# A state-space and mixture-of-experts block: new order for the fill and the first turn, identity matmuls in TensorE's waits, and the last expert in two chunks

## Chip, cores and metric

The kernel runs on one core of a Trainium2 chip. The metric is the device time of one execution in microseconds (us): the median of the runs, beside one execution that the hardware profiler recorded.

## What is computed

The input is 32 images of 16x16 positions with 64 channels, so 32 x 256 tokens. The reference, cut to what matters:

```python
x = x + conv(ln(x))
def conv(x):
    xbcdt = u @ W_in
    dt = softplus(xbcdt[..., 160:] + dt_bias)
    V_scaled = V * (dt * A)[..., None]
    KV = einsum('bls,blhp->bhsp', B_ssm, V_scaled)
    y = einsum('bls,bhsp->blhp', C_ssm, KV) + V * D
    y = (y - mean) / sqrt(var + 1e-5) * ln_gamma + ln_beta
    return y @ W_out
x = x + ffn(ln(x))
def ffn(x):
    top_w, top_i = top_k(x @ Wg + bg, 2)
    w_dense = scatter(softmax(top_w), top_i)
    out = 0
    for e in range(8):
        h = gelu(x @ W1[e] + b1[e])
        out = out + w_dense[:, e:e+1] * (h @ W2[e] + b2[e])
```

## The kernel before

The tokens are cut into eight groups of four images (1,024 tokens, eight tiles of 128). Each group passes two halves of work. The mixing half: layer norm (`stats_in`, `centre_in`, `scale_in`, `low_half` on VectorE, a reciprocal root `scales_in` on GpSimd); eight transposes on TensorE (`transposes`, L681); the projection to V, B and dt in three parts (`vbd_of`, L728); softplus on ScalarE and `steps`, `scale_v` on VectorE; the state KV (`kv_of`, L749 or L754) and two small products (`kg_of` L762, `rg_of` L778); `add_constant` and `low_rg` on VectorE, which bring that product to SBUF as `rg` and its low half; the output y (`y_of`, L794), its squares on ScalarE (`squares`, L560), a reciprocal root on GpSimd and the sum into x1 (`finish_first_mix` for group 0 on VectorE, `finish_mix` for the others on GpSimd). The expert half: a second layer norm (`ffn_stats`, `ffn_centre`, `ffn_scale`, `ffn_split`), eight transposes (`flip`, L808), router logits (`logits_of`, L850), the two best experts (`top_two`, `gate_weights`), the gates through DRAM and back as 16 broadcast loads on SP's queue (L322, L330), and for each of eight experts two first products (`first_products`, L823), two GELUs (`gelu`, L594), a second product (`second_product`, L837), a weighing (`weigh`, L1234) and a sum (`add_expert`, L277). The sum is transposed back (`flip_sum`, L873), x1 is added (`add_x`, L1243) and 256 KB are stored.

Each engine has its own list of instructions in program order, written out by hand, and semaphores are what ties them together. `fill()` on each engine holds the mixing half of groups 0 to 2 in part and the router of group 0; then `turn(g)` for g = 0 to 7 runs the eight experts of group g, one per step p, with the mixing half of later groups laid between the steps. `BEHIND` = 2: the second product of expert e stands two steps behind its first products.

PSUM has eight banks. Banks 2, 3 and 0, 1 take the first products, 4 and 5 the second products, 6 and 7 (`shared`) everything else once the fill is over. The f32 operands of the projection, the router and the state are split into a high and a low 16-bit half; `FULL_K` = 3 says that groups 0 to 2 take `kv_of` with whole f32 operands and later groups with the split halves:

```python
if g < FULL_K:
    ins = pe.matmul(kv_p(g)[:, 32 * b:32 * b + D_STATE], v[g % 2][:, cols],
                    bd[g % 2][:, t, 0:D_STATE], start=(t == 0), stop=True,
                    skip_group_check=True)
    continue
for a, w in ((v_hi[g % 2], b_hi), (v_hi[g % 2], b_lo), (v_lo, b_hi)):
```

## Time and profile before

| what | value |
|---|---|
| runs | 319.7 us median of 3 (318.37 to 321.48) |
| the profiled execution | 320.04 us |
| its span, first to last instruction | 318.2 us |
| mean granted clock of TensorE over the span | 0.971 |
| TensorE busy | 288.0 us (91%) |
| VectorE busy | 227.5 us (72%) |
| ScalarE busy | 213.6 us (67%) |
| GpSimd busy | 153.2 us (48%) |

The span leaves out 1.8 us of the execution's own time that lie before its first and behind its last instruction. The first product of turn 0 starts at 50.63 us in the span and that of turn 1 at 84.59 us, so the fill takes some 50 us, a turn some 34 us. A line as L823 is a line of the kernel; PE is TensorE, PEld its weight loads, DVE VectorE, ACT ScalarE, POOL GpSimd and SP the queue of DMA issues.

### The profile page before, as it was taken

The numbers are of one execution on the slowest core, as the hardware profiler recorded it, in microseconds if no ns is written. First come the engines' busy times: TensorE is split into PE (matmuls) and PEld (weight loads), VectorE is DVE, ScalarE is ACT, GpSimd is POOL, SyncE is SP. The second block draws the span as 40 slices with busy tenths as digits, with TensorE's granted clock in tenths as the row PEclk, the third lists the DMA queues.
The fourth block names the chain that finished last, engine by engine and source line by source line (L and its number), as shares of the span: only waits on it lengthen the run. The fifth ranks groups of instructions, "written<-read, shape, count | busy, mean of one in ns | idle before, by whom it ended". The sixth has DMA issues, their size and how long they took to land.

```text
span 318.2 us, 6243 instructions
## 1 busy us (share of the span) xinstructions
PE 288.0 (91%) x2092; PEld 126.0 (40%) x2092; DVE 227.5 (72%) x714; ACT 213.6 (67%) x418; POOL 153.2 (48%) x125
## 2 busy tenths in 40 slices
PE   0588749999999999999999999999999999899992
PEld 0577735533343334333443344342434223232330
DVE  4786688399959896998789896887767475921324
ACT  1345249797769777987778787976667666567550
POOL 5240700746783199607980598237802680432070
PEclk9999678799999999999999999999999999999999
DMA  3980000191271017201460136211810062128011
GB/s 83 211 187 2 1 0 3 33 210 27 62 175 36 2 54 173 79 0 40 106 153 9 35 104 134 33 34 45 195 32 27 26 175 79 34 65 195 11 33 33
DMA packets 48047, 23.35 MB, mean 73 GB/s; under 512 B 6912, under 2 KB 47504, under 8 KB 48016
## 3 DMA queue, kind: packets, MB, share of 16 engines
q1 hardware_dynamic: 47136, 22.92, 29.9%
q8 instruction: 16, 0.26, 0.3%
q10 hardware_dynamic: 880, 0.05, 0.2%
q14 instruction: 15, 0.12, 0.1%
HBM read 20.59 MB, written 2.36 MB: 72 GB/s over the span
## 4 chain that ended last, share of the span: by engine, by line
PE 73%; ACT 11%; DVE 8%; issue 5%; DMA 1%; POOL 1%; DVEq 0%; ACTq 0%; POOLq 0%
PE bank L837 31%; PE bank L823 23%; ACT h L594 4%; PE bank L728 4%; PE bank L794 3%; PE bank L749 3%; PE bank L762 2%; ACT L524 2%; ACT sq L560 2%; PE bank L808 1%; PE bank L778 1%; DVE hw L1221 1%; DVE wd L1224 1%; ACT L528 1%; PE bank L754 1%
## 5 line engine op out<-in xcount | busy, mean ns | idle before, releaser
L594 ACT ACTIVATE h<-bank,b_c 128x1024 f32<-128x1024 f32 x128 | 136.2, 1113 | 42.5 <-PE bank L823 41.9
L837 PE MATMUL bank<-h,w_s 128*64 128x512 f32 x512 | 123.5, 604 | 0.0
L1234 DVE SCALAR_TENSOR_TENSOR wy<-bank,b_c,gb 128x512 f32<-128x512 f32 x64 | 47.6, 747 | 45.3 <-PE bank L837 45.2
L823 PE MATMUL bank<-xt,w_hi 64*128 64x512 f16 x512 | 77.6, 382 | 1.4 <-ACT h L594 1.0
L277 POOL TENSOR_TENSOR acc<-acc,wy 128x512 f32<-128x512 f32 x46 | 65.8, 1430 | 14.3 <-DVE wy L1234 11.8
L837 PEld LDWEIGHTS bank<-h,w_s 128*64 128x64 f32 x512 | 31.2, 136 | 52.9 <-issue 50.8
L277 POOL TENSOR_TENSOR acc<-wy 128x512 f32<-128x512 f32 x8 | 10.1, 1268 | 86.8 <-PE bank L873 82.1
L823 PE MATMUL bank<-xt,w_lo 64*128 64x512 f16 x256 | 48.8, 378 | 0.0
L823 PEld LDWEIGHTS bank<-xt,w_hi 64*128 64x128 f16 x512 | 19.4, 95 | 45.0 <-ACT h L594 19.8
L961 DVE BATCH_NORM_STATS2 st<-x 128x6 f32<-128x64 f32 x128 | 17.7, 211 | 19.5 <-POOL x L411 15.6
L400 POOL TENSOR_TENSOR rstd_y<-veps_y,neg_half 128x8 f32<-128x8 f32 x8 | 13.2, 1644 | 29.1 <-DVE veps_y L1178 28.7
L823 PEld LDWEIGHTS bank<-xt,w_lo 64*128 64x128 f16 x256 | 12.6, 95 | 15.4 <-issue 0.6
L387 POOL TENSOR_TENSOR x<-x,bw 128x512 f32<-128x512 f32 x8 | 14.5, 1814 | 8.3 <-ACT bw L479 8.3
L374 POOL TENSOR_TENSOR rstd<-veps,neg_half 128x8 f32<-128x8 f32 x8 | 14.4, 1798 | 6.8 <-DVE veps L975 5.8
L560 ACT ACTIVATE sq<-bank 128x128 f32<-128x128 f32 x64 | 17.1, 280 | 0.6 <-PE bank L794 0.3
L395 POOL TENSOR_TENSOR rstd<-veps,neg_half 128x8 f32<-128x8 f32 x8 | 13.6, 1697 | 6.8 <-DVE veps L975 6.8
L508 ACT ACTIVATE v<-bank 128x384 f32<-128x384 f32 (+1 forms) x24 | 11.0, 460 | 8.1 <-PE bank L728 7.8
L498 ACT COPY ut<-bank 128x1024 f16<-128x1024 f16 x8 | 8.1, 1017 | 12.0 <-PE bank L681 12.0
L794 PE MATMUL bank<-rg,ut 128*128 128x192 bf16 x64 | 15.3, 279 | 0.3 <-DVE rg_lo L1158 0.3
L681 PE MATMUL bank<-ident,us 128*128 128x128 f16 x64 | 6.2, 255 | 10.1 <-DVE us L1064 10.1
L794 PE MATMUL bank<-rg_lo,ut 128*128 128x192 f16 x64 | 15.0, 273 | 0.0
L728 PE MATMUL bank<-vbd_hi,ut 128*128 128x152 f16 x64 | 13.3, 272 | 1.2 <-ACT ut L498 1.1
(129 smaller groups left out, 424.5 us busy)
## 6 DMA issues: line engine op xcount, KB each, us to landing
gb<-gates_dram SPq DMA_DIRECT2D x128, 128.0 KB, 4.8
out_dram<-out_s SPq DMA_DIRECT2D x8, 256.0 KB, 2.3
w<-in_L_ffn_W_dram SPq DMA_DIRECT2D x2, 512.0 KB, 6.2
x<-in_x_dram SPq DMA_DIRECT2D x2, 256.0 KB, 3.3
x<-in_x_dram SPq DMA_DIRECT2D x1, 512.0 KB, 4.0
w_s<-in_L_ffn_W_dram SPq DMA_DIRECT2D x1, 512.0 KB, 7.2
gates_dram<-wdt SPq DMA_DIRECT2D x8, 32.0 KB, 1.8
w_vbd<-in_L_conv_W_in_dram SPq DMA_DIRECT2D x2, 36.0 KB, 2.9
```

Of the source, the lines that this page charges most:

```text
L277: eng.tensor_tensor(acc[:, :], first[:, :], wy[e % WBUFS][:, :], ALU.add).then_inc(S["acc_added"], 1)
L374: pool.tensor_tensor(rstd[:, :], veps[:, :], neg_half[:, :], ALU.pow).then_inc(S["rstd_ready"], 1)
L387: pool.tensor_tensor(xg, xg, bw[:, :].unsqueeze(1).to_broadcast([P, TILES, C]), ALU.add).then_inc(S["xbw_ready"], 1)
L395: pool.tensor_tensor(rstd2[:, :], veps2[:, :], neg_half[:, :], ALU.pow).then_inc(S["rstd2_ready"], 1)
L560: ins = act.activation(sq[:, j, :], yo_p(g, b)[:, j * RG:j * RG + D_INNER], ACT.Square, accum_out=ssq[:, t:t + 1])
L594: act.activation(h32[c % BUFS][:, :], z_p[c % 2][:, :], ACT.Gelu, bias=b1_c[:, c:c + 1], scale=1.0 / WSCALE).then_inc(S["h_ready"], 1)
L728: ins = pe.matmul(vbd_p(g, part)[:, t - t0, :], ut[g % 3][:, t * P:(t + 1) * P], w[:, :], start=(t == t0 and w is vbd_hi), stop=True, skip ...
L794: ins = pe.matmul(yo_p(g, b)[:, j * RG:(j + 1) * RG], ut[g % 3][:, t * P:(t + 1) * P], w[:, b * RG:(b + 1) * RG], start=(j == 0 and w is r ...
L823: ins = pe.matmul(z_p[c % 2][:, k * HALF:(k + 1) * HALF], w[rows, c * P:(c + 1) * P], xt[g % 2][rows, part * HALF:(part + 1) * HALF], star ...
L837: ins = pe.matmul(y_p[e % 2][k * C:(k + 1) * C, :], w2_s[:, c, :], h32[c % BUFS][:, k * HALF:(k + 1) * HALF], start=(c == HALVES * e), sto ...
L961: ins = dve.bn_stats(s[:, t, :], src[:, t * C:(t + 1) * C])
L1234: dve.scalar_tensor_tensor(out=wy[e % WBUFS][:, :], in0=y_p[e % 2], scalar=b2_c[:, e:e + 1], in1=gb[e][:, :], op0=ALU.add, op1=ALU.mult).t ...
```

## The change

Four things are done at once.

1. TensorE gets 199 matmuls of the 16-bit identity with itself (128x128, `keep_busy`) at ten places of the fill, into banks that nothing reads at that time: 44 ahead of the first transposes, 18 behind them, 20, 10, 4, 5 and 10 around `kv_of(0)` to `vbd_of(1)`, 34 ahead of `kv_of(1)`, 30 ahead of `flip(0)` and 24 ahead of `logits_of(0)`.
2. The fill has another order. `FULL_K` is (1, 2): group 0 takes the split `kv_of`, so VectorE does `split_b(0)` and the low half of V. `flip(0)` goes to bank 3 and stands ahead of `rg_of(1)`. On VectorE `scale_in(2)` moves behind `low_rg(0)`, `stats_in(3)` and `add_constant(1)` move behind `ffn_split(0)`. On GpSimd `scales_in(2)` moves ahead of `add_bw(0)` and `scales_in(3)` to the end of the fill. ScalarE loads group 2's projection ahead of `copy_kg(1)`. `transposes(3)` leaves the fill.
3. Turn 0 has an order of its own on three engines (`first_turn`): the same work, each piece at another step, with `transposes(3)` in step 0, `y_of(2)` in steps 5 and 6, and the gates of group 1 flipped at the end of step 7; ScalarE copies them at the start of turn 1.
4. At the end the second product, the weighing, the sum, the transposes, the addition of x1 and the store of the last expert are done in two chunks of 256 columns, into two banks and two stores.

```diff
-        FILL_V, FILL_Y, FULL_K = 3, 2, 3
+        FILL_V, FILL_Y, FULL_K = 3, 2, (1, 2)
...
+        def flip_p(g):
+            return (bank(3) if g == 0 else shared[1]).bitcast(F16)
...
+            def keep_busy(times, to):
+                for _ in range(times):
+                    pe.matmul(to[:, 0:P], ident16[:, :], ident16[:, :], start=True, stop=True)
...
             def fill():
+                keep_busy(44, bank(6))
                 transposes(0)
+                keep_busy(18, bank(6))
                 for part in range(3):
                     vbd_of(0, part)
                 prepare_weights()
                 transposes(1)
+                keep_busy(20, bank(6))
                 prepare_rg_const()
                 prepare_bw()
+                keep_busy(10, bank(6))
                 kv_of(0)
+                keep_busy(4, bank(4))
                 kg_of(0)
+                keep_busy(5, bank(4))
                 rg_of(0)
                 for part in range(3):
                     vbd_of(1, part)
+                keep_busy(10, bank(4))
...
+                keep_busy(34, bank(1))
                 kv_of(1)
...
+                pe.wait_ge(S["om_ready"], 1)
+                keep_busy(30, bank(4))
+                flip(0)
                 rg_of(1)
-                flip(0)
+                keep_busy(24, bank(4))
...
+                split_b(0)
                 finish_weights()
...
-                stats_in(3)
                 inner_variance(0)
...
                 ffn_stats(0)
                 ffn_centre(0)
-                add_constant(1)
-                centre_in(3)
+                split_router_weights()
                 ffn_scale(0)
                 ffn_split(0)
+                step_inputs(2)
+                stats_in(3)
+                add_constant(1)
                 low_rg(1)
-                step_inputs(2)
-                split_router_weights()
+                centre_in(3)
                 scale_in(3)
                 low_half(3)
                 top_two(0)
...
+            def last_second_product():
+                g, e = GROUPS - 1, EXPERTS - 1
+                pe.wait_ge(S["h_ready"], UNITS * GROUPS)
+                pe.wait_ge(S["wy_ready"], EXPERTS * g + e - 1)
+                for part in range(2):
+                    for c in range(HALVES * e, HALVES * (e + 1)):
+                        for k in range(2):
+                            ins = pe.matmul(last_y[part][k * C:(k + 1) * C, 0:CHUNK], w2_s[:, c, :],
+                                            h32[c % BUFS][:, k * HALF + part * CHUNK:k * HALF + (part + 1) * CHUNK],
...
-                    for e in range(EXPERTS - BEHIND - 1, EXPERTS):
+                    for e in range(EXPERTS - BEHIND - 1, EXPERTS - 1):
                         weigh(g, e)
-                    for e in range(EXPERTS - LATE, EXPERTS):
-                        add_expert(dve, g, e)
-                    add_x(g)
+                    add_expert(dve, g, EXPERTS - 2)
+                    for part in range(2):
+                        weigh_last(part)
+                        add_last(part)
+                    for part in range(2):
+                        add_last_x(part)
```

How the instructions stand is shown at three places. The first is VectorE in the middle of the fill, around the second layer norm of group 0 (`xf` is the normed input of the experts, `xs` its split, `rg` the state product of group 1). Before:

```order
L983 SCALAR_TENSOR_TENSOR xc2<-msum2,x1 128x512 [waits msum2_ready]
L1150 TENSOR_TENSOR rg<-bank,rg_const 128x768 [waits rg_psum,y_psum]
L983 SCALAR_TENSOR_TENSOR xc<-msum,x1 128x512 [waits u_ready,msum_ready]
L990 TENSOR_TENSOR xf<-xc2,rstd2 128x512 [waits rstd2_ready,xc2_ready]
L1139 CAST xs<-xf 128x512 [waits xf_ready]
L1141 TENSOR_TENSOR xs<-xf,xs 128x512 [waits xs_hi]
L1158 TENSOR_TENSOR rg_lo<-rg 128x768 [waits rg_sum]
L1076 TENSOR_TENSOR zdt<-bd0,dt_b 128x64 [waits vbd_sbuf]
```

In the changed kernel, from the row behind `xf` on:

```order
L1267 CAST xs<-xf 128x512 [waits xf_ready]
L1269 TENSOR_TENSOR xs<-xf,xs 128x512 [waits xs_hi]
L1204 TENSOR_TENSOR zdt<-bd0,dt_b 128x64 [waits vbd_sbuf]
L1210 SCALAR_TENSOR_TENSOR zneg<-zdt 128x64 [waits ez_ready,z_ready]
L1212 TENSOR_SCALAR zmax<-zdt 128x64
L1089 BN_STATS st<-x1 128x6 x8
L1092 TENSOR_TENSOR mdiff<-st 128x8 [waits stats_ready]
L1093 SCALAR_TENSOR_TENSOR m2<-st 128x8
L1095 TENSOR_TENSOR msum<-st 128x8
L1097 SCALAR_TENSOR_TENSOR mq<-mdiff 128x8 [waits mdiff_ready]
L1103 SCALAR_TENSOR_TENSOR veps<-m2,mq 128x8 [waits rstd_ready,mq_ready,m2_ready]
L1278 TENSOR_TENSOR rg<-bank,rg_const 128x768 [waits rg_psum,y_psum]
```

`rg` stood ahead of `xf` and now stands behind `xs`, the step inputs of group 2 and the moments of group 3.

The second place is TensorE in the same stage: the last row of group 2's projection, `rg_of(1)`, `flip(0)` and the first row of the logits. Before:

```order
L728 MATMUL bank<-vbd_lo,ut2 128x152
L778 MATMUL bank<-kg,wc_t 128x192 [waits om_ready,kg_sbuf]
L778 MATMUL bank<-kg,wc_t 128x192 x3
L808 MATMUL bank<-ident16,xs 128x128 [waits rg_sum,xs_ready]
L808 MATMUL bank<-ident16,xs 128x128 x7
L850 MATMUL bank<-wg_hi,xt0 128x2x8 [waits xt_sbuf,w_split]
```

In the changed kernel, from `kg_of(1)` on:

```order
L812 MATMUL bank<-jw,kvt 128x192 [waits kvt_sbuf]
L958 MATMUL bank<-ident16 128x128 [waits om_ready]
L958 MATMUL bank<-ident16 128x128 x29
L860 MATMUL bank<-ident16,xs 128x128 [waits om_ready,xs_ready]
L860 MATMUL bank<-ident16,xs 128x128 x7
L828 MATMUL bank<-kg,wc_t 128x192 [waits om_ready,kg_sbuf]
L828 MATMUL bank<-kg,wc_t 128x192 x3
L958 MATMUL bank<-ident16 128x128 x24
L904 MATMUL bank<-wg_hi,xt0 128x2x8 [waits rg_sum,xt_sbuf,w_split]
```

The transposes of `xs` no longer stand behind `rg_of(1)`, and 30 and 24 identity matmuls stand in front of the transposes and of the logits.

The third place is VectorE at the end of the program, from the weighing of expert 5 of the last group on. Before:

```order
L1234 SCALAR_TENSOR_TENSOR wy1<-bank,b2_c,gb5 128x512 [waits acc_added,gb_loaded5,mm2_done]
L1234 SCALAR_TENSOR_TENSOR wy2<-bank,b2_c,gb6 128x512 [waits acc_added,gb_loaded6,mm2_done]
L1234 SCALAR_TENSOR_TENSOR wy3<-bank,b2_c,gb7 128x512 [waits acc_added,gb_loaded7,mm2_done]
L277 TENSOR_TENSOR acc<-acc,wy2 128x512 [waits acc_added,wy_ready]
L277 TENSOR_TENSOR acc<-acc,wy3 128x512 [waits acc_added,wy_ready]
L1243 TENSOR_TENSOR out_s<-bank,x1 128x512 [waits out_done,flipped]
```

In the changed kernel:

```order
L1362 SCALAR_TENSOR_TENSOR wy1<-bank,b2_c,gb5 128x512 [waits acc_added,gb_loaded5,mm2_done]
L1362 SCALAR_TENSOR_TENSOR wy2<-bank,b2_c,gb6 128x512 [waits acc_added,gb_loaded6,mm2_done]
L287 TENSOR_TENSOR acc<-acc,wy2 128x512 [waits acc_added,wy_ready]
L1383 SCALAR_TENSOR_TENSOR wy3<-bank,b2_c,gb7 128x256 [waits acc_added,gb_loaded7,mm2_done]
L1392 TENSOR_TENSOR acc<-acc,wy3 128x256 [waits acc_added,wy_ready]
L1383 SCALAR_TENSOR_TENSOR wy3<-bank,b2_c,gb7 128x256 [waits acc_added,gb_loaded7,mm2_done]
L1392 TENSOR_TENSOR acc<-acc,wy3 128x256 [waits acc_added,wy_ready]
L1403 TENSOR_TENSOR out_s<-bank,x1 128x2x2x64 [waits out_done,flipped]
L1403 TENSOR_TENSOR out_s<-bank,x1 128x2x2x64 [waits flipped]
```

The sum of expert 6 moved ahead of the weighing of expert 7, which became two halves with their sums between them.

## Rows read from the trace of the kernel before

**Rows 1.** The page's 40 slices of the span: TensorE's busy tenths and granted clock.

```profile
PE   0588749999999999999999999999999999899992
...
PEclk9999678799999999999999999999999999999999
```

**Rows 2.** Busy time by stretch; columns: stretch, length, five engines, granted clock, DMA.

```profile
10.10:30.10 20.00, 17.90 (x102) 15.09 (x103) 16.03 (x57) 10.07 (x37) 3.99 (x3) 1.00 0.65 133
43.80:50.60 6.80, 4.94 (x48) 4.34 (x48) 6.43 (x39) 5.00 (x20) 0.00 (x0) 0.50 0.00 0
57.40:60.80 3.40, 3.14 (x16) 1.62 (x18) 0.97 (x8) 1.20 (x5) 2.31 (x2) 0.50 0.04 10
```

**Rows 3.** TensorE's waits from 0 to 50.6 us, the two longest behind the first.

```profile
PE bank L808 <- DVE xs L1141: 3.5, 1, 3.5
PE bank L749 <- DVE v L1111: 2.8, 1, 2.8
```

**Rows 4.** TensorE's timeline: start, length, line, operation, idle time before it.

```profile
10.15 1.01 PE L681 MATMUL bank<-ident,us 128*128 128x128 f16 x8 [10.15 <-DVE us L1064]
...
30.11 0.62 PE L681 MATMUL bank<-ident,us 128*128 128x128 f16 x8
...
50.63 0.60 PE L823 MATMUL bank<-xt,w_hi 64*128 64x512 f16 x4
...
55.46 1.89 PE L749 MATMUL bank<-bd,v 128*128 128x16 f32 x16
...
84.59 0.61 PE L823 MATMUL bank<-xt,w_hi 64*128 64x512 f16 x4
```

**Rows 5.** The chain that ended last: start, length, what; kv of groups 0 and 3.

```profile
18.75 3.35 PE bank L749 x16
...
90.33 0.69 PE bank L754 x24
```

**Rows 6.** VectorE's timeline, fill and end of turn 0.

```profile
17.00 1.22 DVE L1111 TENSOR_TENSOR v<-v,da 128x1024 f32<-128x1024 f32 x1
...
26.56 0.96 DVE L1158 TENSOR_TENSOR rg_lo<-rg 128x768 f16<-128x768 f32 x1
...
28.14 0.23 DVE L1076 TENSOR_TENSOR zdt<-bd,dt_b 128x64 f32<-128x64 f32 x1
...
30.29 0.17 DVE L975 SCALAR_TENSOR_TENSOR veps<-m,mq 128x8 f32<-128x8 f32 x1
...
34.06 0.69 DVE L1171 TENSOR_TENSOR x<-x,om 128x512 f32<-128x512 f32 x1
...
41.07 0.96 DVE L1150 TENSOR_TENSOR rg<-bank,rg_const 128x768 f32<-128x768 f32 x1 [3.78 <-PE bank L778]
...
42.54 0.68 DVE L990 TENSOR_TENSOR xf<-xc,rstd 128x512 f32<-128x512 f32 x1
...
43.72 0.69 DVE L1141 TENSOR_TENSOR xs<-xf,xs 128x512 f16<-128x512 f32 x1
...
84.08 2.17 DVE L1118 TENSOR_TENSOR v_lo<-v 128x1024 f16<-128x1024 f32 x1
```

**Rows 7.** GpSimd's timeline: the reciprocal root that the first xf waits for.

```profile
36.77 2.03 POOL L395 TENSOR_TENSOR rstd<-veps,neg_half 128x8 f32<-128x8 f32 x1 [0.62 <-DVE veps L975]
```

**Rows 8.** ScalarE's timeline: the first GELU.

```profile
52.13 2.14 ACT L594 ACTIVATE h<-bank,b_c 128x1024 f32<-128x1024 f32 x2
```

**Rows 9.** All engines' timeline at the end of the program.

```profile
306.47 5.37 PE L837 MATMUL bank<-h,w_s 128*64 128x512 f32 x24
...
310.17 0.75 DVE L1234 SCALAR_TENSOR_TENSOR wy<-bank,b_c,gb 128x512 f32<-128x512 f32 x1 [0.97 <-PE bank L837]
...
311.89 0.75 DVE L1234 SCALAR_TENSOR_TENSOR wy<-bank,b_c,gb 128x512 f32<-128x512 f32 x1 [0.97 <-PE bank L837]
312.55 1.48 DVE L277 TENSOR_TENSOR acc<-acc,wy 128x512 f32<-128x512 f32 x2
...
314.78 0.69 DVE L1243 TENSOR_TENSOR out_s<-bank,x 128x512 f32<-128x512 f32 x1 [0.75 <-PE bank L873]
```

More of the change, by code:

```diff
@@ L502, in copy_vbd @@
                 act.wait_ge(S["vbd_psum"], 3 * g + part + 1)
[L503 to L504 removed]
+                if part == 0 and g > FILL_V + 1:
+                    act.wait_ge(S["b_split"], splits(g - 2))
                 if part == 0 and g > 1:
@@ L617, in fill @@
                 copy_kvt(1)
-                copy_vbd(2, 0)
+                for part in range(3):
+                    copy_vbd(2, part)
                 copy_kg(1)
-                copy_vbd(2, 1)
-                copy_vbd(2, 2)
                 high_w1(1)
+                softplus(2)
                 flip_out(0)
-                softplus(2)
                 gelu_tables()
@@ L627, in fill, with first_turn @@
                     squares(1, b)
-                copy_ut(3)
-                tanh_of(0)
+            def first_turn():
+                for p in range(EXPERTS):
+                    if p == 3:
+                        copy_vbd(3, 1)
+                    if p == 4:
+                        copy_vbd(3, 2)
+                    if p == 6:
+                        squares(2, 1)
+                    if p == 7:
+                        squares(2, 3)
+                    gelu(0, HALVES * p)
+                    if p == 5:
+                        squares(2, 0)
+                        flip_out(1)
+                    if p == 7:
+                        tanh_of(1)
+                    gelu(0, HALVES * p + 1)
+                    if p == 0:
+                        copy_ut(3)
+                        tanh_of(0)
+                    if p == 1:
+                        copy_vbd(3, 0)
+                        copy_wdt(0)
+                    if p == 2:
+                        copy_kvt(2)
+                    if p == 3:
+                        copy_kg(2)
+                    if p == 4:
+                        softplus_tables()
+                        softplus(3)
+                        gelu_tables()
+                    if p == 6:
+                        squares(2, 2)
             def turn(g):
                 a, b, c, d = g + 1, g + 2, g + 3, g + 4
+                if g == 0:
+                    first_turn()
+                    return
+                if g == 1:
+                    copy_wdt(1)
                 for p in range(EXPERTS):
-                    if p == 0 and g > 0 and has(c):
+                    if p == 0 and has(c):
                         copy_ut(c)
@@ L653, in turn @@
                     gelu(g, HALVES * p + 1)
-                    if p == 1 and g == 0:
-                        copy_wdt(0)
                     if p == 0 and has(c):
@@ L904, in fill, with first_turn @@
                     y_of(1, b)
-                transposes(3)
                 pe.wait_ge(prep_act, PREP_B1_S)
                 pe.wait_ge(S["vbd_sbuf"], 3 * FILL_V)
+            def first_turn():
+                for p in range(EXPERTS):
+                    first_products(0, p, True)
+                    if p == 0:
+                        transposes(3)
+                    if p == 1:
+                        vbd_of(3, 0)
+                        flip_gates(0)
+                    if p == 2:
+                        kv_of(2)
+                    if p == 3:
+                        kg_of(2)
+                    if p == 4:
+                        pe.wait_ge(S["vbd_sbuf"], 3 * FILL_V + 3)
+                        rg_of(2)
+                    if p == 5:
+                        y_of(2, 0)
+                        flip(1)
+                    if p == 6:
+                        y_of(2, 2)
+                        logits_of(1)
+                    if p >= BEHIND:
+                        second_product(0, p - BEHIND)
+                    if p == 2:
+                        vbd_of(3, 1)
+                    if p == 3:
+                        vbd_of(3, 2)
+                    if p == 5:
+                        y_of(2, 1)
+                    if p == 6:
+                        y_of(2, 3)
+                    if p == 7:
+                        transposes(4)
+                        flip_gates(1)
             def turn(g):
                 a, b, c, d = g + 1, g + 2, g + 3, g + 4
+                if g == 0:
+                    first_turn()
+                    return
                 for p in range(EXPERTS):
-                    first_products(g, p, g == 0)
-                    if p == 1 and g == 0:
-                        pe.wait_ge(S["vbd_sbuf"], 3 * FILL_V + 2)
-                        flip_gates(0)
+                    first_products(g, p, False)
                     if p == 0 and has(c):
@@ L945, in turn @@
                 if g == GROUPS - 1:
-                    for e in range(EXPERTS - BEHIND, EXPERTS):
+                    for e in range(EXPERTS - BEHIND, EXPERTS - 1):
                         second_product(g, e)
-                    flip_sum(g)
+                    last_second_product()
+                    last_flip_sum()
             fill()
@@ L1290, in fill, with first_turn @@
                 low_w1(1)
+            def first_turn():
+                dve.wait_ge(b2_loaded, 32)
+                inner_variance(1)
+                for p in range(2, EXPERTS):
+                    if p >= 3:
+                        weigh(0, p - 3)
+                    if p == 2:
+                        ffn_stats(1)
+                        ffn_centre(1)
+                    if p == 3:
+                        ffn_scale(1)
+                        ffn_split(1)
+                    if p == 4:
+                        step_inputs(3)
+                        add_constant(2)
+                        low_rg(2)
+                    if p == 5:
+                        split_b(3)
+                        stats_in(4)
+                        steps(3)
+                    if p == 6:
+                        centre_in(4)
+                        scale_in(4)
+                        top_two(1)
+                    if p == 7:
+                        gate_weights(1)
+                        scale_v(3)
             def turn(g):
```

105 lines of the change are left out of this document (76 added, 29 removed).

## The prediction

> **What bounds the kernel now.** I read the stretches of the span first, then TensorE's waits in the fill, then the timelines of the engines that end those waits, and the last engine steps at the end. From turn 1 on TensorE is busy in nine tenths or more of nearly every slice [rows 1], and the change leaves those turns as they are; what can move is the time to the first product of turn 0 (50.63), turn 0 itself (to 84.59, so 33.96 us) [rows 4], and the end behind the last product. In the fill TensorE waits 10.1 us for the first normed tokens [rows 4], 3.5 for the split xs of group 0 and 2.8 for the scaled V of group 1 [rows 3]. What it does between runs mostly at the lower of its two levels, 1.2 GHz. The slices show 6 to 8 tenths in slices five to eight and full clock before that [rows 1], and the stretch to 30.1 says 1.00 [rows 2]. There the record says more than it knows: eight transposes of 128 columns took 1.01 us at 10.15 and 0.62 at 30.11 [rows 4], so one costs 0.111 us in the first case and (1.01 - 0.62) / 7 = 0.056 in the second. TensorE was at half clock from 10 to 30 us with 17.90 us of work, from 43.8 to 50.6 with 4.94 (clock 0.50), and again inside turn 0 from 57.4 to 60.8 with 3.14 (0.50) [rows 2].
>
> **The change, step by step.** I follow group 0 through the fill; every number is a time in the span.
>
> *To kv of group 0.* Before, it ended at 18.75 + 3.35 = 22.10 [rows 5]. The 44 identities take 44 x 0.111 = 4.9 us at the low clock and lie in the first wait of 10.1; I take their delay as 0 (bound: 0.5). If the clock is up when the tokens come, the transposes save 0.4 and the 16 projection matmuls of 152 columns 16 x 0.065 = 1.05; ScalarE's copies trail them, so I take 1.0 for both. Then V is scaled at 16.0 to 17.2 instead of 17.00 to 18.22 [rows 6]. The split form adds on VectorE two small casts, which fall into its wait for softplus, and the low half of V. That low half took 2.17 beside GpSimd's work at 84.08; the like pass over 768 columns took 0.96, so 1.28 for 1,024 [rows 6]. GpSimd is idle here, so I take 1.25 (range 1.2 to 2.2): 18.45. The 24 small matmuls took 0.69 in group 3 [rows 5]: kv ends at 19.2, 2.9 earlier.
>
> *To the state product in SBUF (`rg_lo`).* Before 26.56 + 0.96 = 27.52 [rows 6]. Now VectorE's own list is the bound: behind the low half of V stand the moments of group 2 (zdt to veps of group 3's stage, 28.14 to 30.46, is 2.32 with 0.5 of step inputs, so 1.8), a 512-column pass (0.69) and a 1,024-column pass (1.22) [rows 6]: 22.15. Then rg and rg_lo, 0.96 each. GpSimd's `add_bw(0)` now falls beside rg_lo; how long that holds VectorE lies between 0 and 2.17 - 1.28 = 0.9, and I take 0.4. 24.45, 3.1 earlier. The 4, 5 and 10 identities cost 0.056 each, 1.1 in all, behind ScalarE's copies and VectorE's list.
>
> *To x1.* 34.06 + 0.69 - 27.52 = 7.23 before [rows 6], mostly ScalarE's squares and GpSimd's root, which the clock does not touch; 0.3 off for the faster first image: 31.4.
>
> *To xs.* From x1 to the root on GpSimd took 36.77 + 2.03 - 34.75 = 4.05 [rows 7], from xf to xs 43.72 + 0.69 - 42.54 = 1.87 [rows 6]. Between them VectorE had waited 3.78 for `rg_of(1)` [rows 6], because rg stood ahead of xf in its list; now it stands behind. xs is ready at 31.4 + 4.05 + 1.87 = 37.3 instead of 44.41. TensorE must be free then: kv of group 1 starts at about 30.1 and takes 1.89 at the high clock [rows 4], the projection 1.05, kg about 0.5, and 30 x 0.056 = 1.7: 35.3. So the wait of 3.5 shrinks to 2 and nothing stands late.
>
> *To the first product.* What is late next is rg of group 1: behind xs VectorE has step inputs and moments, 2.32, then rg and rg_lo, 1.92: 41.6 with a wait or two. On TensorE the transposes, `rg_of(1)`, 24 x 0.056 = 1.35 of identities and the logits end near 40.4. Then y of group 1, 16 matmuls of 192 columns at 0.084: 1.35. First product at 43.0, 7.6 earlier.
>
> *Turn 0.* The same work, plus eight transposes, 0.6. The stretch at half clock (3.14 us of work, so 1.6 lost) may not come back; group 2 keeps its f32 kv, in whose company it came, so I count half, -0.8. The first GELU came 1.50 behind the first product [rows 4, 8]; now it waits for the squares of group 1, some 1.9 behind: +0.4. `top_two(0)` stands behind rg_lo and group 3's scaling, so the gates leave for DRAM some 1.2 later within the turn; the first weighing then ends 2 us ahead of the second product that waits for it (estimate), so 0, and up to 4 if it does not. Sum +0.2 (bounds -1.6 and +4): 34.1, turn 1 at 77.1, 7.5 earlier. Moving the flip of group 1's gates to the end of step 7 delays their loads by one step; they are wanted some 12 us later.
>
> *The end.* Before, the last weighing began at 311.89 and x1 was added at 315.47 [rows 9]. Now the sum of expert 6 follows its weighing at once, at 310.17 + 0.79 = 310.96 (1.48 for two sums is 0.79 from one to the next), and the first chunk's weighing starts at 311.6. A half-width pass lies between half of 0.75 and all of it; I take 0.45, and 0.42 for a sum. Weigh 311.6, sum 312.1, weigh 312.45, sum 312.95 to 313.4, transposes 0.5, x1 by 314.3: 1.2 earlier (0.5 to 1.9). The second products of the chunks end near 312, ahead of that. The last store is half as large; I count nothing for that.
>
> Sum against the profiled execution: 320.04 - 7.5 - 1.2 = 311.3. The median of the runs lies 0.3 lower: 311.0.
>
> **The rivals.**
>
> *The clock stays down in the middle of the fill.* The identities only pay if they raise it; if not, they stand in front of work. With 34 + 30 + 24 of them between 27 and 46 us at 0.111 instead of 0.056 they cost 4.8 more, kv of group 1 1.8, projection and y 2.4: TensorE becomes the bound, and the first product comes between 46 and 49.5. For it: the waits are longer than the identities in places (2 us ahead of xs), and the small-column kv did not hold the clock at 57.4. Against it: the identities are of the shape that ran at 0.056. Total 314 to 317.5, I say 315. The Trainium skill, "TensorE: Matmul & The Clock Gate", Part 1, advises to count the ramp as under 1% of a typical span, by which the identities could give back under 3.2 us; that also lands at 315 or so. The trace does not bear it out: 26 us of the work in rows 2 was done at the low clock.
>
> *Turn 0 gives it back.* The gates come later against a turn that starts earlier, and ScalarE's list now holds copies that wait for TensorE ahead of GELUs. If the first weighing decides, from 2 us of lateness on, turn 0 grows by up to 4: 315. Against: even in the half-clock stretch of turn 0 TensorE worked 3.14 of 3.40 us [rows 2], so before it waited little.
>
> *Slower.* The clock does not rise before turn 0 at all. Then 199 x 0.111 = 22 us of identities stand in the fill. Its three long waits hold 16.4 [rows 3, 4], of which 10.1 lie at the start, where only 44 stand: the 155 others, 17.2 us, meet 6.3 of waiting and the about 6 us that the new order frees. The first product comes near 52 and turn 0 is longer by the transposes and late gates, 2 us; less 1.2 at the end: 322.5. It decides from the point where the identities run over the waits in more places than the new order frees. [...] Against it: they are issued as plain matmuls, and the transposes at 30.11 ran at the high level behind a run of y matmuls.
>
> *More.* Turn 0 loses its half-clock stretch and its waits whole: 307.5.
>
> **How the numbers follow.** Forecast 0.58 (own range 308.5 to 314), clock down in the middle 0.17, turn 0 gives back 0.12, slower 0.05, more 0.08. The range of 306.5 to 316.5 takes in the first case with its bounds, the last, and most of the second and third. About 1% (3.2 us, down to 316.5) is what a measurement of this kernel can tell from no change. Faster: 0.58 + 0.08 and most of the 0.29: 0.87. Within 1%: 0.09. Slower: 0.04.
>
> **What would show it.** Right: eight transposes near 0.6 us from the first group on; VectorE's wait for rg of group 1 gone and xs near 37; the first product near 43 and turn 1's near 77; the later turns as long as before; x1 added about 3 us behind the last GELU's products. Wrong: transposes of 1.0 us in the fill, identities that end later than what the next matmul waits for, a second product of turn 0 that waits for a weighing, or an end as long as before.

## The result and the profile after

The changed kernel takes 316.26 us (median of 13 runs, 314.79 to 317.01) against 319.7 us before (13 runs): ratio 0.9881 (95% interval 0.9862 to 0.9901). The gain is 3.4 us; 8.7 were forecast. The profiled execution took 316.5 us with a span of 314.7 us, 3.54 and 3.5 less than before. All times below are in the span, except medians and ratios. One execution of `e14` (316.59 us) was over 1.5% slower than the fastest of that kernel and is left out of its time and ratio below.

Up to turn 0 the profile came out as forecast, but for a clock of 0.51 from 20 to 23 us. VectorE's timeline of the changed kernel (start, length, line, operation, idle time before it), against [rows 6]:

```profile
17.03 1.22 DVE L1246 TENSOR_TENSOR v_lo<-v 128x1024 f16<-128x1024 f32 x1
...
23.50 0.96 DVE L1286 TENSOR_TENSOR rg_lo<-rg 128x768 f16<-128x768 f32 x1
...
30.69 0.69 DVE L1299 TENSOR_TENSOR x<-x,om 128x512 f32<-128x512 f32 x1
...
36.67 0.69 DVE L1269 TENSOR_TENSOR xs<-xf,xs 128x512 f16<-128x512 f32 x1
...
39.52 0.96 DVE L1278 TENSOR_TENSOR rg<-bank,rg_const 128x768 f32<-128x768 f32 x1
```

The state product is in SBUF at 24.46, x1 at 31.38, xs at 37.36, and the 3.78 us of waiting ahead of rg of group 1 are gone. TensorE's timeline, against [rows 4], with the first products of turns 0 and 1 and the place between them where the time went:

```profile
9.95 0.62 PE L731 MATMUL bank<-ident,us 128*128 128x128 f16 x8
...
43.00 0.61 PE L875 MATMUL bank<-xt,w_hi 64*128 64x512 f16 x4
...
64.53 0.38 PE L875 MATMUL bank<-xt,w_lo 64*128 64x512 f16 x2
67.97 0.34 PE L844 MATMUL bank<-rg,ut 128*128 128x192 bf16 x1 [3.07 <-DVE rg_lo L1286]
...
69.58 3.68 PE L889 MATMUL bank<-h,w_s 128*64 128x512 f32 x8
...
82.69 0.61 PE L875 MATMUL bank<-xt,w_hi 64*128 64x512 f16 x4
```

The transposes of the first group take 0.62 instead of 1.01. The first product comes at 43.00, 7.63 earlier than before. Turn 0 then takes 82.69 - 43.00 = 39.7 us, where before it took 33.96, so turn 1 is only 1.90 earlier. TensorE waits 3.07 us for the state product of group 2, and the second product behind that wait takes 3.68 us; the same eight matmuls took 1.94 elsewhere in the turn. The busy time by stretch (columns as in [rows 2]) shows why:

```profile
43.00:67.30 24.30, 19.68 (x148) 8.92 (x147) 17.08 (x64) 17.99 (x40) 10.18 (x7) 1.00 0.42 89
67.30:74.10 6.80, 6.12 (x26) 2.69 (x28) 4.48 (x21) 4.39 (x10) 2.88 (x2) 0.50 0.00 0
74.10:82.70 8.60, 8.59 (x75) 3.51 (x72) 7.73 (x38) 6.51 (x20) 5.30 (x4) 1.00 0.01 2
```

TensorE worked 34.39 us of 39.7, 6.12 of them at a granted clock of 0.50 (1.2 GHz), right behind the wait. Half of 6.12 is lost to the clock: 3.06. So the turn holds 31.3 us of work at full clock, 5.3 idle, 3.1 lost. Before, TensorE was busy for 32.58 us of turn 0 (50.63 to 84.59), and the one stretch at half clock there lost 1.57 [rows 2]: 31.0 of work, 1.4 idle, 1.6 lost. So the turn grew by 0.3 us of work, 3.9 of waiting and 1.5 of clock.

What TensorE waited for goes back through GpSimd to one small VectorE instruction. VectorE, changed kernel:

```profile
49.33 1.22 DVE L1239 TENSOR_TENSOR v<-v,da 128x1024 f32<-128x1024 f32 x1
50.47 1.22 DVE L1198 SCALAR_TENSOR_TENSOR w_lo<-w,w_hi 128x1024 f16<-128x1024 f32 x1
51.60 0.17 DVE L1306 TENSOR_SCALAR veps_y<-ssq 128x8 f32<-128x8 f32 x1
55.98 1.11 DVE L1089 BATCH_NORM_STATS2 st<-x 128x6 f32<-128x64 f32 x8 [4.21 <-POOL x L424]
...
60.04 1.68 DVE L1118 TENSOR_TENSOR xf<-xc,rstd 128x512 f32<-128x512 f32 x1 [0.95 <-POOL rstd L408]
...
66.96 0.96 DVE L1286 TENSOR_TENSOR rg_lo<-rg 128x768 f16<-128x768 f32 x1
```

GpSimd's timeline beside it:

```profile
51.85 1.64 POOL L413 TENSOR_TENSOR rstd_y<-veps_y,neg_half 128x8 f32<-128x8 f32 x1 [10.55 <-DVE veps_y L1306]
53.56 1.04 POOL L420 TENSOR_TENSOR om<-o_s,rstd_y 128x512 f32<-128x512 f32 x1
54.68 1.26 POOL L424 TENSOR_TENSOR x<-x,om 128x512 f32<-128x512 f32 x1
```

ScalarE ended the squares of group 1 near 44.9. The 0.17 us that turn them into `veps_y` (`inner_variance(1)`) run at 51.60, because VectorE has the choice of experts, the wait for the gates, a scaling of V and a split of weights ahead of them in its list. GpSimd stood idle for 10.55 us ahead of them, the last 6.7 with the squares ready. Everything behind hangs on it: the mix into x, the moments of x, xf, xs and, as VectorE works its list in order, rg of group 2. Counted from the first product, the moments of x of group 1 start 12.98 us into the turn; before, it was 9.20 (59.83 - 50.63):

```profile
55.45 0.17 DVE L1178 TENSOR_SCALAR veps_y<-ssq 128x8 f32<-128x8 f32 x1
59.83 1.12 DVE L961 BATCH_NORM_STATS2 st<-x 128x6 f32<-128x64 f32 x8 [4.21 <-POOL x L411]
```

The change did not move `inner_variance(1)`: before, it stood behind the same four pieces. But VectorE reached it only 3.85 us earlier (51.60 against 55.45), while the first product came 7.63 earlier. So it fell from 4.82 to 8.60 us into the turn.

The end, against [rows 9]: the last weighing and sum in two chunks, and x1 added at 312.42 instead of 315.47.

```profile
308.28 0.75 DVE L1362 SCALAR_TENSOR_TENSOR wy<-bank,b_c,gb 128x512 f32<-128x512 f32 x1 [0.96 <-PE bank L889]
309.07 0.69 DVE L287 TENSOR_TENSOR acc<-acc,wy 128x512 f32<-128x512 f32 x1
309.68 0.48 DVE L1383 SCALAR_TENSOR_TENSOR wy<-bank,b_c,gb 128x256 f32<-128x256 f32 x1
...
312.00 0.42 DVE L1403 TENSOR_TENSOR out_s<-bank,x 128x256 f32<-128x256 f32 x1 [0.19 <-PE bank L949]
```

That is 3.05 earlier, of which 1.89 is the shift of turn 7, so 1.16 for the end itself. From there to the end of the span 2.28 us pass instead of 2.73, 0.45 for the smaller last store. Sum: 1.90 + 1.16 + 0.45 = 3.51, the span's 3.5.

### The profile page after: what moved, and what is told of

It is laid out like the page before. It is cut to its first block, busy times and chain, and to the rows that moved or that the text cites. A ratio compares the mean times of both kernels' runs of the same rounds, so it can differ in the third digit from the quotient of the medians.

```text
span 314.7 us, 6680 instructions
## 1 busy us (share of the span) xinstructions
PE 290.4 (92%) x2307; PEld 128.6 (41%) x2307; DVE 226.9 (72%) x720; ACT 213.3 (68%) x418; POOL 151.9 (48%) x125
## 4 chain that ended last, share of the span: by engine, by line
PE 62%; ACT 7%; DVE 7%; issue 4%; POOL 1%; ACTq 0%; DVEq 0%
PE bank L889 30%; PE bank L875 21%; ACT h L607 4%; PE bank L844 3%; ACT L537 2%; PE bank L778 2%; PE bank L860 1%; DVE hw L1349 1%; DVE wd L1352 1%; PE bank L804 1%; PE bank L904 1%; PE bank L812 1%; ACT L541 1%; PE bank L925 1%; PE bank L731 1%
## 5 line engine op out<-in xcount | busy, mean ns | idle before, releaser
L1362 DVE SCALAR_TENSOR_TENSOR wy<-bank,b_c,gb 128x512 f32<-128x512 f32 x63 | 46.8, 747 | 47.4 <-PE bank L889 47.2
L287 POOL TENSOR_TENSOR acc<-acc,wy 128x512 f32<-128x512 f32 x46 | 65.1, 1416 | 14.8 <-DVE wy L1362 12.2
L875 PEld LDWEIGHTS bank<-xt,w_hi 64*128 64x128 f16 x512 | 19.5, 94 | 44.0 <-ACT h L607 19.2
L958 PE MATMUL bank<-ident 128*128 128x128 f16 x199 | 14.7, 237 | 5.7 <-DVE ident L1142 5.7
L844 PE MATMUL bank<-rg,ut 128*128 128x192 bf16 x64 | 13.5, 257 | 3.6 <-DVE rg_lo L1286 3.4
L958 PEld LDWEIGHTS bank<-ident 128*128 128x128 f16 x199 | 13.5, 108 | 6.2 <-DVE ident L1142 5.7
L400 POOL TENSOR_TENSOR x<-x,bw 128x512 f32<-128x512 f32 x8 | 13.5, 1691 | 1.7 <-DVE x L1299 1.7
L1118 DVE TENSOR_TENSOR xf<-xc,rstd 128x512 f32<-128x512 f32 x8 | 12.4, 1546 | 2.3 <-POOL rstd L408 1.9
```

The lines of the kernel that those rows point to most:

```text
L287: eng.tensor_tensor(acc[:, :], first[:, :], wy[e % WBUFS][:, :], ALU.add).then_inc(S["acc_added"], 1)
L400: pool.tensor_tensor(xg, xg, bw[:, :].unsqueeze(1).to_broadcast([P, TILES, C]), ALU.add).then_inc(S["xbw_ready"], 1)
L844: ins = pe.matmul(yo_p(g, b)[:, j * RG:(j + 1) * RG], ut[g % 3][:, t * P:(t + 1) * P], w[:, b * RG:(b + 1) * RG], start=(j == 0 and w is r ...
L875: ins = pe.matmul(z_p[c % 2][:, k * HALF:(k + 1) * HALF], w[rows, c * P:(c + 1) * P], xt[g % 2][rows, part * HALF:(part + 1) * HALF], star ...
L958: pe.matmul(to[:, 0:P], ident16[:, :], ident16[:, :], start=True, stop=True)
L1362: dve.scalar_tensor_tensor(out=wy[e % WBUFS][:, :], in0=y_p[e % 2], scalar=b2_c[:, e:e + 1], in1=gb[e][:, :], op0=ALU.add, op1=ALU.mult).t ...
```

## The experiments

Three theories stood at the start for the 5.6 us that turn 0 took beyond the forecast: the late moments of group 1 (V); the late gates and GELUs, which the prediction had as a rival; and the clock alone (C). The table has all runs; the first product and turn 0 are read from TensorE's timeline of each profiled execution, the time is the median. The runs of the kernel before that went along had medians between 319.5 and 320.5, so kernels of different sets are compared by their ratios; differences in us below are of medians.

| kernel | first product | turn 0 | time | ratio (95%) |
|---|---|---|---|---|
| before | 50.63 | 33.96 | 319.70 | |
| changed | 43.00 | 39.69 | 316.26 | 0.9881 (0.9862-0.9901) |
| `e3_no_identities` | 46.44 | 38.56 | 318.28 | 0.9956 (0.9932-0.998) |
| `e5_before_with_identities` | 46.00 | 35.03 | 316.57 | 0.9898 (0.9845-0.9952) |
| `e1_variance_early` | 42.92 | 36.39 | 313.18 | 0.9784 (0.9729-0.984) |
| `e2_identities_in_turn0` | 43.47 | 38.21 | 315.54 | 0.9862 (0.9807-0.9918) |
| `e4_old_end` | 43.68 | 38.93 | 318.21 | 0.9935 (0.9908-0.9961) |
| `e6_whole_kv0` | 42.51 | 38.59 | 315.78 | 0.9882 (0.9836-0.9928) |
| `e7_variance_early_identities` | 44.09 | 35.89 | 313.23 | 0.9783 (0.9741-0.9826) |
| `e9_variance_early_weigh_late` | 43.72 | 36.03 | 313.21 | 0.9788 (0.9748-0.9828) |
| `e10_top_two_first` | 43.16 | 38.58 | 315.59 | 0.989 (0.9858-0.9922) |
| `e11_all_three` | 42.83 | 37.64 | 316.58 | 0.9922 (0.9884-0.9959) |
| `e12_all_whole_kv0` | 44.30 | 37.79 | 316.02 | 0.988 (0.9837-0.9924) |
| `e13_flip_later` | 43.03 | 34.34 | 312.45 | 0.9754 (0.9726-0.9782) |
| `e14_flip_later_whole_kv0` | 43.19 | 36.36 | 312.98 | 0.9748 (0.9704-0.9792) |

**The moments of group 1 forward (e1).** Meant is `inner_variance(1)`, the variance of group 1's y.

```diff
                 steps(2)
+                inner_variance(1)
                 gate_weights(0)
...
                 dve.wait_ge(b2_loaded, 32)
-                inner_variance(1)
```

> The changed kernel with one VectorE instruction moved: the variance of group 1's y (inner_variance(1)) ahead of the gate weights of group 0, into a wait of 1.05 us, instead of behind the second half of W1 at the start of turn 0. Theory V (VectorE's list): turn 0 is long because this variance, whose squares are ready at 44.95, comes at 51.60; GpSimd's mix of group 1, the moments, xf, rg and rg_lo follow, y of group 2 waits 3.07 us for rg_lo, and in that wait the clock falls to 1.2 GHz for 6.8 us. Then the chain starts 4.4 us earlier, the wait and the fall go, turn 0 goes from 39.7 to 33 to 35 us and the time from 316.3 to about 311. Rival S (ScalarE's list): GELUs stand behind copies that wait for TensorE (2.15 and 1.07 us) and behind the softplus tables; then turn 0 shrinks by 1.5 at most, 315. Rival C (the clock falls because of group 2's f32 kv, not because of the wait): the fall at 67.3 stays, turn 0 shrinks by 3, 313.

One instruction moved ahead of seven others in VectorE's list, and turn 0 fell from 39.69 to 36.39, the time by 3.1 us. VectorE's `veps_y` now runs at 46.86, and TensorE's 3.07 us of waiting for the state product are gone. V is the larger part; the time is 2 us short of what V alone said. Of the 4.74 us by which `veps_y` came earlier, 2.9 reach the moments of x (53.07): GpSimd's passes now run beside the scaling of V and the split of weights, which take 2.06 and 2.29 us instead of 1.22 each. What is left of the turn, TensorE's timeline:

```profile
46.09 0.61 PE L875 MATMUL bank<-xt,w_hi 64*128 64x512 f16 x4 [1.14 <-ACT h L607]
...
50.99 1.96 PE L799 MATMUL bank<-bd,v 128*128 128x16 f32 x16
52.88 3.46 PE L889 MATMUL bank<-h,w_s 128*64 128x512 f32 x8
```

A wait for the first GELU, and a second product at the lower clock again, in another place.

**Identities in the wait (e2).** They stand in the 3.07 us of the changed kernel.

```diff
                     if p == 5:
+                        pe.wait_ge(S["wy_ready"], 2)
+                        keep_busy(44, bank(5))
                         y_of(2, 0)
```

> The changed kernel with 44 more identity matmuls in turn 0, in the wait of 3.07 us for rg_lo, into bank 5, which is free there. It separates the wait from the clock. Theory V: the wait stays, but the clock stays up; the work from 67.3 to 74.1 (6.12 us busy at 0.50) loses 3 us, so turn 0 goes from 39.7 to about 36.6, the time to 313.2. If the fall has another cause than the wait (rival C): no change, 316.3. If the identities delay y: up to 2.5 us more, 318.8.

```profile
65.30 2.63 PE L958 MATMUL bank<-ident 128*128 128x128 f16 x44
68.43 0.26 PE L844 MATMUL bank<-rg,ut 128*128 128x192 bf16 x1 [0.50 <-DVE rg_lo L1288]
...
69.31 1.94 PE L889 MATMUL bank<-h,w_s 128*64 128x512 f32 x8
```

The stretch at half clock was gone from the turn. The profiled executions of the four kernels that keep this wait (changed, e3, e4 and e6, 2.9 to 3.1 us) all have such a stretch behind it, so the fall did come of the wait; how long it lasts differs, 6.8 us in the changed kernel and some 3.4 in the other three. But the turn fell by 1.5 us only and the time by 0.7 (the intervals of the two ratios overlap), not 3.1: TensorE now waited 1.4 us at the end of the turn, for the gates of group 1 that VectorE wrote late. C alone falls; half of what the clock gave back went to VectorE's list.

**Identities and order apart (e3, e5).** The changed kernel without its 199 identities, and the kernel before with the same 199 at the same places of its fill.

```diff
-                for _ in range(times):
+                for _ in range(0):
```

> The changed kernel without its 199 identity matmuls (these compute nothing that is used). Theory: they hold the clock up from 9.3 us on and stand in no one's way; without them the fill is at 1.2 GHz for most of its length, the first product comes at 46 to 48 instead of 43.0, and the time is 319 to 321. Rival (they bring nothing, the new order does it all): the first product stays within 1 us of 43.0, 316 to 317.

```diff
             def fill():
+                keep_busy(44, bank(6))
                 transposes(0)
+                keep_busy(18, bank(6))
                 for part in range(3):
                     vbd_of(0, part)
...
```

> The kernel before with the same 199 identity matmuls at the same places of its fill and nothing else changed. Theory (order and clock each bring about half of the 7.6 us in the fill): first product at 46 to 47, turn 0 as before or 1.6 shorter, 314 to 316. Rival (the clock alone does it, as rg of group 1 then comes before VectorE wants it): first product at 43 to 44, turn 0 about 34, 312 to 313, which is faster than the changed kernel. Rival (identities delay work in the old order): 320 or more.

The times are 318.28, below the expected 319 to 321, and 316.57, above the expected 314 to 316. From the four kernels: identities bring the first product 4.63 us forward in the old order and 3.44 in the new one, the order 4.19 and 3.00. But the order costs turn 0 4.6 us in either case (38.56 against 33.96, 39.69 against 35.03), more than it gains ahead of it: turn 1 starts at 85.00 against 84.59 without identities and at 82.69 against 81.03 with them. Single first products scatter by some 1.3 us (last section), so the smaller of these differences are rough. Without identities, what is left of the change is 1.4 us, about what its end is worth. That e5's own turn 0 is 1.1 us longer than before goes with a wait of 1.19 us of TensorE for ScalarE's copy of `ut` (at 48.66), which the kernel before does not have.

**The old end (e4).**

```diff
-            for part in range(2):
-                sp.wait_ge(S["out_ready"], GROUPS + part)
...
+            store(GROUPS - 1)
```

> The changed kernel with the end as it was before: the last expert weighed, added, flipped and added to x1 whole, and stored once. Theory (the end's term of the prediction is as large as the profile says): the turns stay as they are (first product 43.0, turn 0 39.7) and the time is the 316.3 us of the changed kernel plus 1.2 for the chunks and 0.45 for the smaller last store: 317.9. Rival (the chunks only shift work that the store hides): 316.3 to 316.8.

Measured 318.21, 1.95 us more than the changed kernel. From the start of turn 7 to the end of the span its profile has 36.6 us and that of the changed kernel 35.0. The chunks and the smaller store are worth the 1.6 us that the profile said.

**kv of group 0 whole (e6).** It undoes the split of B and of V for group 0.

```diff
-        FILL_V, FILL_Y, FULL_K = 3, 2, (1, 2)
+        FILL_V, FILL_Y, FULL_K = 3, 2, (0, 1, 2)
...
-                split_b(0)
```

> The changed kernel with kv of group 0 in whole f32 matmuls, as before, so without the split of B and the low half of V of group 0. Theory (the split form hardly matters once the clock is up: 16 matmuls at the high level take 1.9 us against 1.25 us of VectorE and 0.7 of matmuls for the split form): kv ends within 0.3 us of 19.1, the first product comes within 0.5 of 43.0, 316.3 us within 0.5. Rival (the split form pays as forecast, since the clock falls in these small matmuls and they take 3.35): kv ends near 20.6, the first product near 44.5, 317.7 us. Rival (VectorE's list is the bound of the state product, and is now shorter by 1.7): first product near 42, 315.3.

```profile
17.44 1.91 PE L799 MATMUL bank<-bd,v 128*128 128x16 f32 x16
```

With the clock up the 16 matmuls take 1.91 instead of 3.35 [rows 5], and VectorE's list is 1.7 us shorter. The first product came 0.5 us earlier, which is within the scatter of one execution, and the time stayed (0.9882 against 0.9881). The split form of kv of group 0 is worth nothing that these runs show.

**The rest of turn 0 (e7, e9, e10, e11).** Both of the next two start from e1. e7 fills its two first waits with identities; e9 moves the first weighing, which waits for the gates from DRAM, behind the split of group 1.

```diff
                         transposes(3)
+                        pe.wait_ge(S["o_copied"], copied(FILL_Y - 1, 2))
+                        keep_busy(18, bank(4))
...
                         vbd_of(3, 0)
+                        keep_busy(8, bank(4))
```

> The kernel with the moments of group 1 moved forward (313.2 us, turn 0 36.4, half clock from 53.1 to 56.6), plus 18 identities where TensorE waits 1.14 us for the first GELU and 8 where it waits 0.54 for the gates of group 0, in turn 0. Theory (those waits let the clock fall): no stretch at half clock in turn 0, the second product at 52.9 takes 1.94 instead of 3.46, turn 0 34.8, 311.6 us. Rival (the small f32 matmuls of kv ahead of the fall set it, not the waits): the fall stays, 313.2 us, within 0.4. Rival (the fall goes, but ScalarE's and VectorE's lists take half of it back): turn 0 35.6, 312.4.

```diff
-                    if p >= 3:
+                    if p >= 4:
                         weigh(0, p - 3)
...
                         ffn_split(1)
+                        weigh(0, 0)
```

> The kernel with the moments of group 1 moved forward (313.2 us), and the first weighing of turn 0 moved behind the scaling and the split of group 1 on VectorE, so that the 2.64 us for which VectorE waits there for the gates from DRAM no longer stand ahead of the scaling. Theory (late gates are not on the path: TensorE waits for nothing in the rest of turn 0): turn 0 36.4 and 313.2 us, within 0.4. Rival (late gates hold the turn back): xs of group 1 and all behind it 2 us earlier, 311.2 to 312.

Neither moved the time. In both the stretch at half clock was gone from turn 0, in e9 without a single identity in it, so e7 doesn't show that its identities did it; what decides whether it comes is open. In both TensorE waited at the end of the turn instead; e9's timeline:

```profile
77.50 0.62 PE L731 MATMUL bank<-ident,us 128*128 128x128 f16 x8
79.51 0.30 PE L915 MATMUL bank<-ident,wd 128*64 128x128 f32 x1 [1.39 <-DVE wd L1352]
79.75 0.61 PE L875 MATMUL bank<-xt,w_hi 64*128 64x512 f16 x4
```

Late gates of group 0 were not on the path. The gates of group 1 were: the change had put the scaling of group 4 ahead of their choice on VectorE. So e10 took that back, on e1, and e11 joined all of these.

```diff
                     if p == 6:
+                        top_two(1)
                         centre_in(4)
                         scale_in(4)
-                        top_two(1)
```

> The kernel with the moments of group 1 moved forward (313.2 us), and in step 6 of turn 0 the choice of the two experts of group 1 again ahead of the centring and scaling of group 4 on VectorE, as it was before the change. Theory (VectorE's list at the end of turn 0 holds TensorE 1.4 us at the flip of group 1's gates, because 3.7 us of group 4's scaling, stretched beside GpSimd's sums, stand ahead of the choice): that wait goes, turn 0 takes 34.7 to 35.2 where no stretch of it is at half clock and 35.3 to 35.8 with one, and the time is 312.0 us. Rival (what is late next is us of group 4 for the transposes that stand ahead of that flip): the wait moves there with 1 to 1.5 us, 313.2 us within 0.4.

> All of these together: the moments of group 1 forward, the first weighing behind the split of group 1, the choice of experts of group 1 ahead of group 4's scaling, and the 26 identities in turn 0's first two waits. Theory (the waits for the state product, 0.7, and for the gates' flip, 1.4, both go, and nothing else waits): turn 0 34.3 to 34.8, 311.5 us. Rival (the first GELUs behind the squares set what is left): turn 0 35.3, 312.2. Rival (identities and late weighing hold later steps): 313 or more.

Both were slower than e1, by 2.4 and 3.4 us: the wait for the gates became 2.16 us, though the choice was made earlier. VectorE and GpSimd of e10, side by side:

```profile
72.92 0.23 DVE L1320 SCALAR_TENSOR_TENSOR lg<-bank,bg_b 128x64 f32<-128x64 f32 x1 [2.67 <-PE bank L904]
...
78.87 1.10 DVE L1349 TENSOR_TENSOR hw<-hot,gate 128x64 f32<-128x64 f32 x1
79.90 1.30 DVE L1350 TENSOR_TENSOR hw<-hot,gate 128x64 f32<-128x64 f32 x1
81.23 0.23 DVE L1352 TENSOR_TENSOR wd<-hw 128x64 f32<-128x64 f32 x1
```

```profile
78.63 1.26 POOL L400 TENSOR_TENSOR x<-x,bw 128x512 f32<-128x512 f32 x1
79.85 1.26 POOL L287 TENSOR_TENSOR acc<-acc,wy 128x512 f32<-128x512 f32 x1
```

The loss has two parts. The choice waits 2.67 us for the logits, and the scaling, which in e1 had filled that time, now stands behind it: the weighing ahead of the gates starts at 77.35 instead of 76.45, 0.9 us later. The rest, 1.5 us, comes from there to the last of the gates (81.46 against 79.03). Two multiplications that take 0.22 us alone took 1.10 and 1.30, and each ended just behind the GpSimd pass it had started in (79.89 and 81.11); in e1 only the first of them did, with 1.18. The scaling's result sets off GpSimd's passes just when the gates are to be written. The Trainium skill, "SBUF — State Buffer", "Who interferes with whom", says that a VectorE instruction with two SBUF inputs contends with a GpSimd instruction that reads SBUF, and that whichever started first holds the port to its end. These rows agree, with 0.22 us against 1.10 and 1.30. In e11 a stretch at half clock followed the wait into turn 1, from 80.9 to 84.3, and made that turn 35.43 instead of 33.85.

**The flip of group 1's gates behind the first products of turn 1 (e13).** It starts from e9, and takes TensorE off the end of VectorE's list, not the list apart.

```diff
                         transposes(4)
-                        flip_gates(1)
...
                     first_products(g, p, False)
+                    if p == 0 and g == 1:
+                        flip_gates(1)
```

ScalarE's `copy_wdt(1)` moves behind the first GELU of turn 1 to match.

> The kernel with the moments of group 1 forward and the first weighing late (313.2 us), with the flip of group 1's gates on TensorE taken from the end of turn 0 to behind the first products of turn 1, and ScalarE's copy of it behind the first GELU of turn 1. Theory (VectorE's late list at the end of turn 0 costs exactly the 1.4 us that TensorE waits at this flip): turn 0 (first product to first product) 34.4 instead of 36.0, turn 1 0.25 longer for the flip, 311.9 us. Rival (something else is late next: us of group 4 for the transposes, or GELUs behind the copy): turn 1 longer by 1 or more, 313.2 us within 0.4.

```profile
43.03 0.61 PE L875 MATMUL bank<-xt,w_hi 64*128 64x512 f16 x4
...
77.37 0.61 PE L875 MATMUL bank<-xt,w_hi 64*128 64x512 f16 x4
...
78.84 0.30 PE L915 MATMUL bank<-ident,wd 128*64 128x128 f32 x1
```

Turn 0 takes 34.34 us, as expected, and turn 1 34.05. The flip waits for nothing, and nothing else is late in its place. All of turn 0 ran at full clock in this execution:

```profile
43.03:77.37 34.34, 31.49 (x244) 13.98 (x243) 30.43 (x118) 28.56 (x68) 18.19 (x13) 1.00 0.31 63
```

The median is 312.45, ratio 0.9754 against 0.9788 of e9, so about 1 us, of 1.3 expected, though the two intervals overlap. The profiled execution is the fastest of the four, 311.4; the other three had a mean granted clock of 0.980 to 0.984 against its 0.994 and took 312.4 to 312.5; so 34.34 us is turn 0 at full clock, which not every execution had. This version beats the kernel before by 2.5% and the changed kernel by 1.3%.

**Whole kv of group 0 once more (e12 on e11, e14 on e13).** The edit is that of e6.

> The same, with kv of group 0 in whole f32 matmuls. Theory (the split of group 0 costs VectorE 1.7 us and gains TensorE nothing at the high level, so first products come 0.5 us earlier, as they did in the changed kernel): 311.0 us. Rival (no part of it reaches the end): the time of the kernel with the split, within 0.4.

> The same, with kv of group 0 in whole f32 matmuls. Theory: first product 0.5 us earlier than with the split, 311.4 us. Rival (nothing of it reaches the end, or the stretch at half clock falls elsewhere in the fill): 311.9 within 0.6.

Neither separates: 316.02 (314.17 to 317.5) against 316.58 (315.78 to 317.83), and 312.98 (311.59 to 313.5) against 312.45 (311.4 to 312.53). The 0.5 us of e6's first product don't come back here. Turn 0 of e14 took 36.36 us at a mean clock of 0.95, where e13 had 34.34 at 1.00, and TensorE waited in it 1.5 us for a GELU.

## Why the prediction missed

| step | forecast | changed kernel | e13 |
|---|---|---|---|
| kv of group 0 ends | 19.2 | 19.07 | |
| state product in SBUF | 24.45 | 24.46 | |
| x1 of group 0 | 31.4 | 31.38 | |
| xs of group 0 | 37.3 | 37.36 | |
| first product | 43.0 | 43.00 | 43.03 |
| turn 0 | 34.1 | 39.69 | 34.34 |
| turn 1 starts | 77.1 | 82.69 | 77.37 |
| the end | 1.2 earlier | 1.16 | |

- **The fill** came out within 0.15 us at every point. That is luck in part: the same list on TensorE gave first products from 42.83 to 44.09 in other executions, and in this one the clock, which the forecast had as up, was down from 20 to 23 us. One part of its reasoning was idle, though: the split form of kv of group 0 was counted as a gain in the new fill, and e6 shows that the whole form, at the high clock, does as well.
- **Turn 0** is the step that failed: "Sum +0.2 (bounds -1.6 and +4): 34.1". It measured +5.7, beyond the upper bound. The sum began with "The same work", looked at GELUs, gates and weighings, and let all of the 7.6 us of the first product pass to turn 1, without asking when VectorE's list reaches the moments of group 1. They stand where they stood, behind work that is long and waits, and came only 3.85 us earlier, so 3.8 later in the turn than before. e1 measured their place at 3.3 us of the turn and 3.1 of the time.
- The prediction named the gates of group 1 too, and dismissed them: their loads are wanted "some 12 us later". That was true of the loads and beside the point: the flip itself stands ahead of turn 1 on TensorE, and VectorE's list ends late. e13 measured 1.7 us of the turn and 1 us of the time.
- **The half-clock stretch**: half of it was counted as gone. It came back twice as long behind the new wait (3.06 us lost against 1.57); that it was so long is of this execution, as e3, e4 and e6 show some 3.4 us of it, not 6.8. e2 and the kernels that keep the wait show that it followed the wait, and that a clock regained there is worth some 0.7 us, as the list then binds.
- **The rivals.** "Turn 0 gives it back" had the outcome, 315, for another reason: it put the first weighing of group 0 behind late gates. In the changed kernel that weighing, at 58.35, waited for nothing, and e9 shows that such a wait is not on the path of e1 either. "Clock stays down in the middle" fell, as the transposes at 26.30 and 37.42 ran at 0.62 us. The argument by the Trainium skill, "TensorE: Matmul & The Clock Gate", Part 1, that the ramp is under 1% of a typical span, fared better than the prediction allowed: the identities brought 0.6% in the new order and 1.0% in the old one, by medians, though 4.63 us (1.5% of the span) at the first product of the old one.
- **The end** was right, 1.16 for 1.2; the smaller last store added 0.45, counted at nothing.

By the same sum with these sizes: the forecast for the profiled execution, 311.3, plus 5.59 in turn 0, plus 0.04 and less 0.45 at the end, is 316.5, which is what it took.

## What to carry to other kernels

When work is reordered so that a stage starts earlier, follow each engine's list through the next stage too, and look for the shortest instruction that another engine waits for: 0.17 us of VectorE, seven instructions too late, cost 3 us. A wait that a list causes can often be taken away at the waiting engine (the flip moved behind the next products) where reordering the list itself only sets off a collision elsewhere. And price a clean-up of the clock by what binds next: at full clock the same list was simply waited for in another place.

## What the runs showed of the hardware

On TensorE the fill is the same list of instructions in the changed kernel, e1, e2, e4, e7, e9, e10, e11 and e13, yet the granted clock of the record did not fall in the same places. The page's slices of e3 (no identities), e7, e11 and e13, one line from each (the first slices of e3 read full clock, but its transposes at 10.07 and 15.53 took 1.01 and 1.06 us, as at half clock):

```profile
PEclk9999559997999999999999999999999999999999
```

```profile
PEclk9989599999999999999999999999999999999999
```

```profile
PEclk9999999999799999999999999999999999999999
```

```profile
PEclk9979999999999999999999999999999999999999
```

In e11 the clock stayed up through the whole fill and the first product came at 42.83; in e7 it was down near 23 and near 35 us and it came at 44.09. So identities in the waits raise the clock but do not hold it in every execution, and one profile's first product has a scatter of about 1.3 us. An edit that is worth less than that is read from several runs, not from one trace.
